# Recommendation tower on one core: top-layer outputs in one run of 512 columns, seven runs paced over a block

### What does this kernel compute?

```python
e = jnp.stack([tbl_0[ids[:, 0]], ..., tbl_31[ids[:, 31]]], axis=1)   # 2048 x 32 x 64
xi, xj = e[:, idx_i, :], e[:, idx_j, :]                              # 496 pairs i < j
z = jnp.sum(jnp.einsum('bpd,pde->bpe', xi, W) * xj, axis=-1)         # 2048 x 496
h = jnp.concatenate([z, dense_ctx], axis=1)                          # 2048 x 512
h = jnp.maximum(h @ W_top1 + b_top1, 0.0)                            # 512 x 512
h = jnp.maximum(h @ W_top2 + b_top2, 0.0)                            # 512 x 256
y = h @ W_top3                                                       # 256 x 1
```

### Which lines change?

Every piece gets the block's whole width; before, the pieces of blocks 2 and 3, made during blocks 3 and 4, were cut in two halves of 256 columns (but for layer 3), thirteen pieces in place of seven. The waiting rule `spread`, which was zero for seven pieces, now applies to all blocks, and lets one piece go about every 2.6 rounds. The pieces of block 4, after the last products, have the code they had.

```diff
@@ -85,7 +85,7 @@
-PARTS = [2 if WIDE[t] == BANK and t < BLOCKS - 1 else 1 for t in range(BLOCKS)]
+PARTS = [1] * BLOCKS
 PIECES = [[(o, h) for o in range(MLPS) for h in range(1 if o == MLPS - 1 else PARTS[t])] for t in range(BLOCKS)]
@@ -141,7 +141,7 @@
         near, far, todo = 0, 0, list(PIECES[t - 1]) if t else []
         crossed = t == 0
-        spread = (BURSTS - 1) / len(todo) if len(todo) > H1 // P + MLPS else 0
+        spread = (BURSTS - 1) / max(len(todo), 1)
```

### What does the profiler show before the change?

One profiled execution on the slowest core, in us unless ns is written; L12 is line 12 of the kernel. 1 busy time (PEld: TensorE's weight loads), 2 busy tenths in 40 slices (PEclk: granted clock), 3 DMA queues, 4 the chain that ended last, 5 costly groups with the idle time before them and its releaser, 6 DMA issues.

```text
span 809.3 us, 16402 instructions
## 1 busy us (share of the span) xinstructions
PE 771.9 (95%) x4592; PEld 323.7 (40%) x4592; DVE 643.4 (79%) x765; ACT 621.7 (77%) x4756; POOL 483.5 (60%) x516
## 2 busy tenths in 40 slices
PE   2888879999999999999999999999999999999998
PEld 1455434434434333333334443343333443434333
DVE  1577577899987778999987878889978878898960
ACT  1556395898948769999867969789885869889782
POOL 6777777777777777777777777777377740000000
PEclk9999999999999999999999999999999999999999
DMA  4761211112122121111122121112022110001000
GB/s 132 232 228 34 47 47 28 47 28 48 27 55 53 27 53 28 29 41 41 28 53 54 28 53 27 28 35 49 10 54 53 27 43 2 1 2 29 0 2 1
DMA packets 27292, 36.46 MB, mean 45 GB/s; under 512 B 10592, under 2 KB 13840, under 8 KB 27072
## 3 DMA queue, kind: packets, MB, share of 16 engines
q0 software_dynamic: 16384, 16.81, 9.2%
q1 hardware_dynamic: 10528, 18.50, 7.7%
q10 hardware_dynamic: 288, 0.10, 0.1%
HBM read 26.97 MB, written 0.01 MB: 33 GB/s over the span
## 4 chain that ended last, share of the span: by engine, by line
PE 86%; DVE 6%; ACT 4%; issue 2%; POOL 1%; DMA 1%; DVEq 0%; POOLq 0%; ACTq 0%
PE left L519 29%; PE left L533 20%; PE z_sum L550 17%; PE side L574 6%; PE side L497 4%; ACT cprods L675 4%; DVE cprods L772 3%; PE side L578 3%; PE left L510 2%; PE left L574 2%; DVE prods L763 2%; PE left L578 1%; PE left L520 1%; POOL kept L462 1%; DMA raw<-in_tbl,idx 1%
## 5 line engine op out<-in xcount | busy, mean ns | idle before, releaser
L675 ACT ACTIVATE cprods<-cprods 128x64 f32<-128x64 f32 x2304 | 551.7, 245 | 30.2 <-DVE cprods L772 30.1
L462 POOL DMA_INDIRECT raw<-in_tbl,idx x384 | 362.4, 944 | 132.5 <-issue 114.7
L675 ACT ACTIVATION_READ_ACCUMULATOR cprods<-cprods 128x1 f32 x2304 | 440.3, 191 | 0.0
L763 DVE TENSOR_TENSOR prods<-left,x 128x1024 f32<-128x1024 f32 (+2 forms) x360 | 351.9, 1004 | 79.1 <-PE left L520 70.6
L519 PE MATMUL left<-x,w 64*128 64x512 f32 (+2 forms) x720 | 307.8, 529 | 7.5 <-DVE cprods L772 6.6
L520 PE MATMUL left<-x,w 64*128 64x512 f32 (+2 forms) x720 | 308.1, 530 | 0.0
L772 DVE TENSOR_TENSOR cprods<-left,kept 128x1024 f32<-128x1024 f32 x192 | 233.6, 1218 | 55.2 <-PE left L534 50.7
L533 PE MATMUL left<-w,x 64*128 64x512 f32 x384 | 205.8, 619 | 5.9 <-DVE cprods L772 4.1
L534 PE MATMUL left<-w,x 64*128 64x512 f32 x384 | 206.4, 620 | 0.0
L519 PEld LDWEIGHTS left<-x,w 64*128 64x128 f32 x720 | 118.6, 189 | 162.8 <-issue 88.6
L550 PE MATMUL z_sum<-prods,sel 128*32 128x512 f32 (+2 forms) x1520 | 150.8, 515 | 0.0
(11 more groups left out here) (36 smaller groups left out, 250.0 us busy)
## 6 DMA issues: line engine op xcount, KB each, us to landing
raw<-in_tbl,idx POOLq DMA_INDIRECT x384
mixed<-x SPq DMA_DIRECT2D x48, 128.0 KB
kept<-in_tbl,idx POOLq DMA_INDIRECT x128, 2.4
w<-in_w_pairs SPq DMA_DIRECT2D x2, 896.0 KB
mixed<-x SPq DMA_DIRECT2D x16, 96.0 KB
w<-in_w_pairs SPq DMA_DIRECT2D x2, 640.0 KB, 3.8
w<-in_w_pairs SPq DMA_DIRECT2D x1, 1024.0 KB, 7.1
w<-in_w_top SPq DMA_DIRECT2D x1, 1024.0 KB
```

What stands on the lines that cost most here:

```text
L462: pool.indirect_dma_start(rows, None, tables[2 * n + h], bass.IndirectOffsetOnAxis(ap=idx[:, i:i + 1], axis=0),).then_inc(landed, 16)
L675: last = nc.scalar.activation(one, one, ACT.Copy, accum_out=cz[:, c:c + 1])
L763: nc.vector.tensor_tensor(prods_both(q, wide), left_both(u, wide), by, ALU.mult).then_inc(prods_ready, 1)
```

### What were the times without the change?

| | |
|---|---|
| median of three runs | 811.43 us |
| profiled execution, its own time | 811.13 us |
| its span in the profile | 809.3 us |
| TensorE matmul busy | 771.9 us (95%) |
| VectorE busy | 643.4 us (79%) |
| ScalarE busy | 621.7 us (77%) |
| GpSimd busy | 483.5 us (60%) |
| chain that ended last | TensorE 86%, VectorE 6%, ScalarE 4% |
| granted TensorE clock | full in all 40 slices but for rounding |

### Did it help?

The kernel now needs 0.65% more time.

| | before | after |
|---|---|---|
| median, four executions each | 811.21 us | 816.40 us |
| ratio, 95% interval | | 1.0065 (1.0050 to 1.0079) |
| profiled execution, its own time | 811.13 us | 816.75 us |
| its span | 809.3 us | 815.0 us |

A forecast was written before the change was run, and what follows sets the result against it. TensorE was taken to set rounds holding a run, VectorE those without. From 811.4 us, merging saves 5.0 and twelve more empty rounds cost 8.4, giving 814.8 us, range 809.0 to 818.5.

The forecast's parts named there:

- each merge saves 0.4 us: Blocks 3 and 4: two half runs at 2.12 us become one of 3.8, saving 0.4 us a pair, 5 us for twelve.
- an emptied round loses 0.7 us: Blocks 3 and 4: twelve more rounds without a run each lose 0.7 us against TensorE's pace, 8.4 us in all.
- VectorE sets these rounds: Rounds without a run: VectorE, busy 75.02 of 80 us, sets them at 9.45 us, where TensorE could do 8.65.
- the strongest way to the other side: Empty round behind a full run: TensorE runs ahead, loss falls to 0.2 us, time about 808.8 us; chance of faster 0.2.
- the pacing in blocks 1 and 2 costs nothing: Blocks 1 and 2: pacing only moves runs that were whole before, so nothing was put down.
- The count of empty rounds stays: Blocks 1 and 2: the number of rounds without a run stays the same, the reason for putting nothing down.

### Why was the prediction right?

The forecast was slower, 814.8 us in 809.0 to 818.5; measured were 816.4, a loss of 5.2 us where 3.4 was forecast. The mechanism held; that the sum came so near is in part luck, since two terms that it hadn't were of opposite sign.

Main cause: the products come in rounds, each closed by a pair of selector reductions, and a run is the four matmuls of a top-layer piece that stands in a round. Joining two half runs into one leaves a round of products without a run, an empty one, and there TensorE waits for VectorE to free its product banks. Such a round takes 9.45 us both before and after, where TensorE alone would need 8.65. With VectorE's multiplications of near products (those that the selector reductions sum) cut to half their columns in blocks 3 and 4 of the changed kernel, the empty rounds with a transpose fell to 8.65 to about 9 us and these two blocks from 373.7 to 360.4 us; with half of ScalarE's sums left out they stayed at 373.7. With both relieved, in both kernels, the merged blocks were 4.8 us shorter than the halved ones, though with the full work they were 3.8 us longer.

Point by point:

- That each merge saves 0.4 us, twelve 5 us, on TensorE's path: right. A half run cost 2.12 us, a full one 3.83, and with the other engines relieved the twelve merges gave 4.8 us.
- That an emptied round loses 0.7 us, 8.4 in all: a little too small. Where a half run left, its round became only 1.3 to 1.4 us shorter in place of 2.12; where a full run entered a round that was empty before, it cost 3.0 to 3.35 in place of 3.83. Over blocks 3 and 4 that adds up to 9.7 us, 0.8 for each of the twelve, the difference that the forecast had read from its rows. What hid this is a gain that the forecast didn't have: at the end of block 3 layer 3's short run made its round 11.37 us long before, against 10.34 in the changed kernel, where that short run lies in an earlier, empty round and costs nothing. So -4.9 + 9.7 - 1.0 = +3.8 us.
- That VectorE sets these rounds: right in that they shorten when VectorE has less to do and not when ScalarE has, as the two reliefs show. VectorE's work alone doesn't fill them, however: in one of 9.42 us it was busy 8.99 and waited 0.43 for TensorE's first product, so the round is a loop through both engines. The forecast read it from VectorE's 75.0 busy of 80 us, but ScalarE's 74.4 would have told the same story; the share of busy time couldn't decide it. The pace of the starts points to VectorE: TensorE's late products come 1.13 us apart, as VectorE's multiplications do.
- That VectorE, drained behind a full run, might let TensorE run ahead through the next round (the strongest way to the other side, 0.2 us lost for 0.7): it didn't happen. The round right behind a full run took 9.45 us, like one behind another empty round. Three banks hold too little: four products come at TensorE's pace, 0.85 to 0.97 us apart, the other three at VectorE's.
- That the pacing in blocks 1 and 2 costs nothing, since runs only move: wrong, and it is most of what the sum missed. With the pacing alone the kernel took 812.81 us beside 810.62, block 1 2.1 us more and block 2 0.5 less. In block 1 the early rounds wait for ScalarE's sums (busy 13.00 of 13 us from 105 to 118 us before), so that some of a run's time there cost nothing; the pacing moved four runs, and a transpose, into later rounds that TensorE sets. The rounds from 96.4 to 141.9 us before, 45.5 us, took 43.6 after, but the ten rounds behind them 74.3 in place of 70.3. Not every early place was cheap: a round that lost a run of layer 2, and nothing else, went from 7.83 to 6.11 us. The granted clock fell in the early rounds too (0.64 from 110 to 120 us after), in every kernel with the pacing; what share of the 2.1 us this has wasn't isolated. "The count of empty rounds stays" was true and not enough: it counts, too, which engine sets the round that a run leaves and the one that it enters.
- In blocks 3 and 4 the pacing itself didn't hurt: with the merge alone they lost 4.5 us, with merge and pacing 3.8.

The two parts alone cost 5.7 us (merge) and 2.2 us (pacing) in medians, both together 5.2. The parts don't add up to the whole, since the pacing takes back 0.7 us of the merge's loss in blocks 3 and 4, and the merge alone had 0.6 us in block 1, with a fall of the granted clock, that the whole doesn't have on top of the pacing's loss. With these two the spans in the profiles agree (5.4 + 1.7 - 0.7 - 0.6 = 5.8 us beside 5.7); of the medians 1.4 us aren't accounted for.

### What carries over to other kernels?

Where an engine that feeds a short ring of buffers waits in every round without other work, that filler work is worth more in many small pieces than in few large ones, even if each piece pays for its edges. Before merging, count the rounds that lose their filler, and find out who sets a round without it, by the pace of the starts and not by busy shares. Before moving work to spread it evenly, look at each place for the engine that sets it: where the engine of that work waits anyway a part of it is free, and elsewhere it costs its full length. A merge of this kind pays once the other engine is faster; here it gave 4.8 us when VectorE and ScalarE had less to do.

### What did the runs show of the hardware?

VectorE's multiplications of 128x1024 float32 last 1.22 us each in the records, but start 1.13 us apart when nothing holds them up, so the sum of their durations overstates what a round needs. Seven multiplications and three reductions (0.41 us each) add up to 9.75 us, more than the round of 9.45 us that held them. The Trainium skill, "Vector Engine (DVE) Microarchitecture Reference", section 5.2, gives 1.0417 ns per column plus about 75 ns per instruction in a row of them, measured on integer streams; for 1024 columns that is an estimate of 1.14 us, and this trace agrees with 1.13.

The granted clock fell to half in block 1 after TensorE had waited for freed buffers, here in the table by stretch of the kernel after (the stretch and its length, then busy us and records of TensorE's matmuls, its weight loads, VectorE, ScalarE and GpSimd, then the granted clock, the DMA share and GB/s):

```profile
105.00:110.00 5.00, 2.56 (x8) 0.80 (x8) 1.92 (x2) 5.00 (x41) 3.77 (x4) 0.70 0.14 26
110.00:115.00 5.00, 4.32 (x13) 1.92 (x15) 4.37 (x7) 3.88 (x32) 3.78 (x4) 0.50 0.17 31
```

The 0.50 is the lower of the two levels, 1.2 GHz. What a fall costs depends on where it comes. The kernel before with VectorE and ScalarE relieved in blocks 3 and 4, its block 1 unchanged, had a clock of 0.78 from 105 to 110 us and of 0.88 from 110 to 115, while ScalarE was busy all 10 us, and block 1 took 139.9 us as at a full clock. With the merge alone, and block 1 in the same order, the clock was 0.83 from 110 to 120 us and the block 0.6 us longer. Of thirteen executions of the unchanged kernel beside those of the merge alone and the pacing alone, seven had a mean clock of 0.997 or 0.998 and spans of 808.6 to 809.0 us, and six a full one and 808.6 to 809.6 us. The Trainium skill, "TensorE: Matmul & The Clock Gate", section Terms, puts the penalty at the throttled time times the share of the clock that is lost; by that a mean clock of 0.997 would be an estimated 2.4 us of 809, and these executions show none of it. No trace shows where in them the clock fell; a stretch that ScalarE sets, as above, would explain it. How much the fall cost in the changed kernel itself wasn't isolated.
